# Sums with the real parts first, first products with the high halves first, and weight pieces at other places

**Profiler page.** How to read it: one execution, slowest core, us unless ns; L and a number is a source line. 1 busy time by engine, 2 the same in 40 slices (tenths; PEclk the granted TensorE clock), 3 DMA queues, 4 the chain that set the end, 5 groups by cost and what they waited for, 6 DMA issues and landing times.

```text
span 333.9 us, 5852 instructions; the slowest of 8 cores (326.8 to 333.9 us)
## 1 busy us (share of the span) xinstructions
PE 287.3 (86%) x2030; PEld 171.7 (51%) x2030; DVE 259.2 (78%) x492; ACT 215.5 (65%) x550; POOL 48.0 (14%) x41
## 2 busy tenths in 40 slices
PE   0047499999999899899899899996799899999896
PEld 0047384564765655656556556644444344455452
DVE  6999787988998898899789889785966576549341
ACT  6989545289897797886986985777563655312100
POOL 7476000000005013022031050000000000022000
PEclk9999988999999999999999999999799999999999
DMA  7999929935524926916907800940186997000011
GB/s 99 234 261 185 269 74 236 339 109 157 122 70 134 288 83 160 299 49 171 318 18 208 300 0 0 353 152 3 67 310 188 314 331 301 0 0 2 0 54 74
DMA packets 11405, 52.85 MB, mean 158 GB/s; under 512 B 1648, under 2 KB 2288, under 8 KB 9328
## 3 DMA queue, kind: packets, MB, share of 16 engines
q1 hardware_dynamic: 10080, 49.29, 47.0%
q0 software_dynamic: 1152, 3.15, 6.2%
q10 hardware_dynamic: 144, 0.04, 0.1%
HBM read 54.57 MB, written 1.05 MB: 167 GB/s over the span
## 4 chain that ended last, share of the span: by engine, by line
DVE 36%; PE 24%; issue 18%; ACT 15%; DMA 5%; DVEq 0%; ACTq 0%
PE bank L1051 11%; DVE group L575 9%; ACT work L843 6%; DVE work L940 4%; DMA stage<-in_wo 4%; ACT work L885 3%; DVE work L926 3%; DVE group L639 2%; PE bank L1085 2%; PE bank L1087 2%; PE bank L1086 2%; PE bank L718 2%; ACT group L634 2%; PE bank L720 1%; PE bank L719 1%
## 5 line engine op out<-in xcount | busy, mean ns | idle before, releaser
L718 PE MATMUL bank<-group,x_high 128*128 128x256 f16 (+1 forms) x256 | 84.1, 329 | 0.2
L719 PE MATMUL bank<-group,x_high 128*128 128x256 bf16 (+1 forms) x256 | 84.0, 328 | 0.0
L720 PE MATMUL bank<-group,x_low 128*128 128x256 f16 (+1 forms) x256 | 84.0, 328 | 0.0
L1051 PE MATMUL bank<-group,oT 128*128 128x512 f16 (+1 forms) x256 | 58.4, 387 | 3.8 <-DVE work L926 2.2
L575 DVE TENSOR_TENSOR group<-stage,group 128x1536 bf16<-128x1536 f32 x28 | 48.5, 1752 | 0.0
L1051 PEld LDWEIGHTS bank<-group,oT 128*128 128x128 bf16 x256 | 25.0, 99 | 35.6 <-issue 8.2
L553 ACT ACTIVATE group<-stage 128x1536 f16<-128x1536 f32 x24 | 36.2, 1509 | 0.0
L639 DVE TENSOR_TENSOR group<-stage,group 128x2048 bf16<-128x2048 f32 x12 | 27.4, 2289 | 10.3 <-ACT group L634 10.2
L718 PEld LDWEIGHTS bank<-group,x_high 128*128 128x128 f16 x256 | 25.1, 98 | 19.5 <-issue 7.2
L720 PEld LDWEIGHTS bank<-group,x_low 128*128 128x128 f16 x256 | 25.2, 98 | 16.9 <-issue 1.5
L634 ACT ACTIVATE group<-stage 128x2048 f16<-128x2048 f32 x12 | 23.0, 1915 | 15.9 <-DMA stage<-in_wo 14.0
(11 more groups left out here) (188 smaller groups left out, 528.8 us busy)
## 6 DMA issues: line engine op xcount, KB each, us to landing
stage<-in_wqkv SPq DMA_DIRECT2D x32, 768.0 KB, 10.0
stage<-in_wo SPq DMA_DIRECT2D x12, 1024.0 KB, 7.8
stage<-in_base SPq DMA_DIRECT2D x8, 512.0 KB, 4.9
work<-in_wo SPq DMA_DIRECT2D x4, 1024.0 KB, 13.8
group<-in_wqkv POOLq DMA_DIRECT2D x8, 384.0 KB, 18.5
out_rows<-h_rows SPq DMA_DIRECT2D x4, 256.0 KB, 2.7
stage<-in_ag SPq DMA_DIRECT2D x1, 544.0 KB, 4.2
bias<-in_base_b SPq DMA_DIRECT2D x1, 512.0 KB, 33.5
```

What stands on the lines that cost most here:

```text
L718: mm(out, xh[:, c, tok], wv[0], start=(c == 0), stop=False, skip_group_check=True)
L719: mm(out, xh[:, c, tok], wv[1], start=False, stop=False, skip_group_check=True)
L720: last = mm(out, xl[:, c, tok], wv[0], start=False, stop=(c == KC - 1), skip_group_check=True)
L1051: last = nc.tensor.matmul(Y[t][y][:], m.oT[:, t, head, :], w, start=(head == 0 and part == 0), stop=(head == HEADS - 1 and part == 1))
```

**Timings so far.**

| what | value |
| --- | --- |
| time, median of 3 (lowest to highest) | 334.95 us (334.94 to 335.86) |
| the profiled execution's own time, and its span on the slowest core | 335.75 us, 333.9 us |
| spans of the 8 cores | 326.8 to 333.9 us |
| mean granted clock of TensorE on the 8 cores, share of full speed | 0.966 to 0.980 |
| busy: TensorE, VectorE, ScalarE, GpSimd | 86%, 78%, 65%, 14% |
| TensorE busy in 34:45, 45:62, 62:72 us | 6.22, 16.86, 9.50 us |
| TensorE busy in 264:299, 299:334 us | 35.00, 30.13 us |
| last wait of TensorE for a low half of Wo, before 262.88 us | 0.89 us |

**Task.**

```python
def reference(x, A_abslog, A_phase, Wq, Wk, Wv, Wo, gate_w, base_w, base_b, lora_A, lora_B):
    # tok: h[b, pos, l] = 2 Re sum_n C[b, pos, n] * (A-1)/log(A) * A[pos, n]^l, l = 0..1023, 64 poles n
    h = tok(A_abslog, A_phase, x, 1024)
    # attn: 32 query heads, 8 key/value heads, D = 128; per head the mean of a gated linear scan
    # (softmaxed q and k, decay log_sigmoid(k)/16) and of a causal window attention with rope; then @ Wo
    h = h + attn(layernorm(h), Wq, Wk, Wv, Wo)
    # ffn: x @ base_w.T + base_b, plus the two best of 8 LoRA experts (rank 16)
    h = h + ffn(layernorm(h), gate_w, base_w, base_b, lora_A, lora_B)
    return h
```

**Modification.** Four things move; the arithmetic stays the same.

1. Sums: of each chunk of 8 positions TensorE now takes all the real parts as soon as `g_re` and `fine_re` are there, and then the imaginary parts, each in two halves of 4 positions with the 128 partitions together in one bank. ScalarE copies each half (128 x 256) when it is finished; before, it copied 64 x 512 for the upper and the lower partitions, once the whole chunk was done, and VectorE copied one of the last two.
2. First products: the key/value product of group 0, tile 0 takes all products with `x_high` first, those with `x_low` last. The transposes ahead of it write banks 5 and 3 for tile 1 instead of 2 and 3.
3. Loop: in the even steps ScalarE does the exponentials of k ahead of the copies of the transposes; of the four pieces of a group's weights, the high halves of the second to fourth and the low half of the second are done at other places.
4. Wo: the high and low halves of the first six pieces are done at other places, and one of the early products is one item earlier.

```diff
-WO_TAIL = {(-1, "t"): [(0, 0, 0)], (0, "kvB"): [(0, 0, 1)], (0, "t"): [(0, 1, 0), (0, 1, 1)], (0, "s"): [(0, 2, 0), (0, 2, 1)],
-           (0, "v"): [(0, 3, 0)], (1, "qa"): [(0, 3, 1)], (1, "pt"): [(1, 0, 0), (1, 0, 1)]}
+WO_TAIL = {(-1, "t"): [(0, 0, 0)], (0, "kvB"): [(0, 0, 1), (0, 1, 0)], (0, "t"): [(0, 1, 1)], (0, "s"): [(0, 2, 0), (0, 2, 1)], (0, "v"): [(0, 3, 0)], (1, "qa"): [(0, 3, 1)], (1, "pt"): [(1, 0, 0), (1, 0, 1)]}
...
+        def sums(q, i, w, e, first):
+            for jj in range(PART):
+                j = q * CHUNK + i * PART + jj
+                for hh in range(HH):
+                    last = nc.tensor.matmul(pH(q, i)[own(hh), jj].rearrange("p c a -> p (c a)"), e[own(hh), j, :],
+                                            w[own(hh), j].rearrange("p c a -> p (c a)"), start=(first and jj == 0), stop=not first,
+                                            skip_group_check=True)
+            return last
         for q in range(CHUNKS):
             pe.wait_ge(g_re, q + 1)
+            pe.wait_ge(fine_re, q + 1)
+            positive(pe, m.h_copied, 2 * (q - 1))
+            for i in range(2):
+                sums(q, i, gre, c2, True)
             pe.wait_ge(g_im, q + 1)
-            pe.wait_ge(fine_re, q + 1)
             pe.wait_ge(fine_im, q + 1)
...
+            for i in range(2):
+                sums(q, i, gim, s2, False).then_inc(h_done, 1)
...
+    def copy(act, q, i):
+        act.wait_ge(h_done, 2 * q + i + 1)
+        js = slice(q * CHUNK + i * PART, q * CHUNK + (i + 1) * PART)
+        a(m.hT.rearrange("p a (c j) -> p j c a", c=SEQS)[:, js], pH(q, i), ACT.Copy).then_inc(m.h_copied, 1)
...
-    pX = [[m.bank[2 * t + j][:].rearrange("p (c n) -> p c n", c=4) for j in range(2)] for t in range(TILES)]
+    pX = [[m.bank[i][:].rearrange("p (c n) -> p c n", c=4) for i in both] for both in ((0, 1), (5, 3))]
...
+        def kv_start():
+            out, tok, cols = KVP[:, 0, :], slice(0, P), slice(QW, GW)
+            for i in range(PAIRS):
+                pe.wait_ge(m.kv_split, i + 1)
+                pe.wait_ge(m.x_high, TILES * (i // 2 + 1))
+                for c in range(2 * i, 2 * i + 2):
+                    for part in range(2):
+                        mm(out, xh[:, c, tok], m.Wg[0][part][:, c, cols], start=(c == 0 and part == 0), stop=False, skip_group_check=True)
+            for c in range(KC):
+                pe.wait_ge(m.x_split, TILES * (c // PAIRS + 1))
+                last = mm(out, xl[:, c, tok], m.Wg[0][0][:, c, cols], start=False, stop=(c == KC - 1), skip_group_check=True)
+            last.then_inc(kv_done, 1)
...
-        run([("kvc", None), ("kg", None), ("tc", 1), ("ke", None), ("qe", 0), ("d", None), ("se", 1), ("o", 2)],
+        run([("kvc", None), ("kg", None), ("ke", None), ("tc", 1), ("qe", 0), ("d", None), ("se", 1), ("o", 2)],
...
-            for at, pieces in (((n - 1, "o"), w[:1]), ((n - 1, "se"), w[1:2]), ((n, "kg"), w[2:3]), ((n, "se"), w[3:]), ((n, "o"), aux),):
+            for at, pieces in (((n - 1, "o"), w[:1]), ((n, "kvc"), w[1:2]), ((n, "d"), w[2:3]), ((n, "o"), w[3:]), ((n, "o"), aux),):
                 highs.setdefault(at, []).extend(pieces)
-            for at, pieces in (((n - 1, "qd"), w[:1]), ((n - 1, "sp"), w[1:2]), ((n, "sp"), w[2:3]), ((n, "sp"), w[3:]),):
+            for at, pieces in (((n - 1, "qd"), w[:1]), ((n, "kr"), w[1:2]), ((n, "sp"), w[2:3]), ((n, "sp"), w[3:]),):
...
-        wo_highs = {(STEPS - 2, "kg"): [0], (STEPS - 2, "se"): [1], (STEPS - 1, "tc"): [2], (STEPS - 1, "se"): [3], (STEPS, "tc"): [4], (STEPS, "se"): [5]}
-        wo_lows = {(STEPS - 2, "kr"): [0], (STEPS - 1, "qd"): [1], (STEPS - 1, "sp"): [2], (STEPS, "sm"): [3], (STEPS + 1, "ptm"): [4, 5]}
+        wo_highs = {(STEPS - 2, "kg"): [0], (STEPS - 2, "qe"): [1], (STEPS - 1, "qe"): [2], (STEPS, "kg"): [3], (STEPS, "tc"): [4], (STEPS, "o"): [5]}
+        wo_lows = {(STEPS - 2, "qm"): [0], (STEPS - 2, "qd"): [1], (STEPS, "kr"): [2], (STEPS, "qm"): [3], (STEPS, "sp"): [4], (STEPS + 2, "kr"): [5]}
...
-            tok["copy_dve"](dve, CHUNKS - 1, 1)
```

More of the change, by code:

```diff
@@ L152, in tokens_stage @@
     h_done = sem("h_done")
-    m.h_copied = [sem(f"h_copied{hh}") for hh in range(HH)]
+    m.h_copied = sem("h_copied")
+    PART = CHUNK // 2
     m.tokens_made = g_im
@@ L171, in tokens_stage @@
     own = lambda hh: slice(hh * NST, (hh + 1) * NST)
-    pH = lambda q, hh: m.bank[2 * (q % 2) + hh][own(hh)].rearrange("p (j c a) -> p j c a", j=CHUNK, c=SEQS)
+    pH = lambda q, i: m.bank[2 * (q % 2) + i][:, 0:HALF // 2].rearrange("p (j c a) -> p j c a", j=PART, c=SEQS)
     multP = m.bank[3][:, 0:MC + FINE]
@@ L402, in tokens_stage @@
                 round_coarse=round_coarse, round_fine=round_fine, decay_coarse=decay_coarse, decay_fine=decay_fine,
-                trig_coarse=trig_coarse, trig_fine=trig_fine, keep_powers=keep_powers, copy=copy, copy_dve=copy_dve, vector=vector)
+                trig_coarse=trig_coarse, trig_fine=trig_fine, keep_powers=keep_powers, copy=copy, vector=vector)
 def norm_stage(nc, io, m):
@@ L414, in norm_stage @@
     kept_rows = [sem(f"kept{t}") for t in range(TILES)]
-    m.x_split = x_lo
+    m.x_split, m.x_high = x_lo, x_hi
     TURNS = COARSE // 4
@@ L424, in norm_stage @@
     R = [m.bank[4 + i] for i in range(4)]
-    pX = [[m.bank[2 * t + j][:].rearrange("p (c n) -> p c n", c=4) for j in range(2)] for t in range(TILES)]
+    pX = [[m.bank[i][:].rearrange("p (c n) -> p c n", c=4) for i in both] for both in ((0, 1), (5, 3))]
     half = lambda j: slice(j * HALF, (j + 1) * HALF)
     def rows(pe):
-        for hh in range(HH):
-            pe.wait_ge(m.h_copied[hh], CHUNKS)
+        pe.wait_ge(m.h_copied, 2 * CHUNKS)
         for a in range(COARSE):
@@ L733, in kv @@
                 last.then_inc(kv_done, 1)
+        def kv_start():
[10 more added lines that the diff above has]
+            last.then_inc(kv_done, 1)
         def kv_second(g):
             if g == 0:
-                kv(0, 0)
+                kv_start()
             kv(g, 1)
@@ L1352, in _ @@
             for q in range(CHUNKS):
-                tok["copy"](act, q, 0)
-                if q < CHUNKS - 1:
-                    tok["copy"](act, q, 1)
+                for i in range(2):
+                    tok["copy"](act, q, i)
             for i in range(4):
```

**Forecast.** TensorE was taken to bound the kernel from the first products on, with gains only where it idles: 1.9 + 0.6 + 3.0 = 5.5 us off 334.95, so 329.5; likeliest 330.2 us, range 327.0 to 333.8 us.

**After the run.** Change in run time: -2.4%.

The change makes the kernel faster: 327.31 us in the median of all four executions, 326.88 us without the one of 366.85 us (326.82 us at best), against 334.95 us, a ratio of 0.976 with a 95% interval from 0.973 to 0.979, so about 8.0 us less. Executions in which the cores of one die ran at a lower clock (366.85 us here, 344.26 us of the sums changed alone) are left out of the comparisons.

A forecast was written before the change was run, and what follows sets the result against it.

The forecast's parts named there:

- The sums end about 1.7 us earlier: End of the sums: real parts done first and half copies end them at about 33.6 us instead of 35.31 us.
- 0.2 us for the first products: First products after the sums: taking the high halves first saves TensorE a gap of about 0.2 us.
- The loop gives 0.6 us: Loop: reordered copies and exponentials gain 0.6 us in all, as odd steps still wait for a feed-forward piece's DMA.
- The 5.6 us of idle time: Loop: TensorE was taken to be idle for 5.6 of 134 us.
- The last steps give 3.0 us: Last steps of attention, 7.4 us idle in 206:264: closed gaps and earlier pieces counted at 3 us.
- the wait behind ScalarE's high half: Last steps: the 1.91 us high half goes behind the exponentials, easing a 2.16 us wait; 0.7 us counted.
- the other gaps: Last steps: TensorE fills gaps of 0.5 to 1.3 us, together about 2.3 us.
- The Wo piece for which ScalarE had waited longest: Last steps: the piece keeping ScalarE waiting 5.04 us until 258.50 us should come about 4 us sooner.
- As queued engines seldom give back every term: Whole kernel: allowance that moved the likeliest time from the summed 329.5 us to 330.2 us.
- The way to the other side: Loop and last steps: later ScalarE work and the early low half end at 340 us; slower by over 0.3%: chance 0.07.

**Why the prediction was right in its direction and too small in its size.**

The main cause of the measured gain is the Wo part: with only the weight pieces and products of Wo at their new places, the kernel took 331.66 us beside 337.03 us, 5.4 us less, of about 8.0 us that the whole change gives. In that stage TensorE's idle time fell from 6.3 to 3.7 us, and the same instructions took 2.9 us less because a stretch of half clock (3.4 or 6.8 us at 1.2 GHz on every core) went away with the gaps that had caused it. Nearly all the rest is the sums, which alone gave 1.8 to 2.0 us.

- *The sums end about 1.7 us earlier, with 0.2 us for the first products, and all of it arrives.* Right. The first transpose came 2.1 us earlier, and the sums changed alone gave 1.8 us (335.21 beside 337.03 us), or 2.0 us if their run of 344.26 us is left out. The stretch that holds the first products shrank by 0.5 us (14.4 to 13.9 us). That part did not run alone; in the other runs that had it the stretch was 14.1 us, beside 14.3 to 14.5 us without it, so 0.2 to 0.4 us is the fair reading.
- *The loop gives 0.6 us.* Not seen. It took 137.9 us before and 138.3 us after, and the loop's part alone had a ratio of 1.000. The 5.6 us of idle time that the forecast started from are those of the slowest core. Counted over the loop as in the table, gaps over 0.15 us add up to 5.5 us on that core, but to 0.4 to 2.9 us on the other seven, 0.9 us in the median of all eight; after the change they are 0.0 to 5.1 us, 1.8 us in the median. So there was little to gain, and moving pieces of 1.5 to 1.75 us between places of ScalarE and VectorE gained none of it.
- *The last steps give 3.0 us, by gaps that close and pieces that arrive earlier.* The gaps closed by 2.6 us in all, near the 3.0 us, but by luck in part: the wait behind ScalarE's high half was priced at 0.7 us and gave 1.5 us (2.16 to 0.64 us), the other gaps were priced at 2.3 us and gave 1.1 us. The Wo piece for which ScalarE had waited longest came 5.6 us sooner, where 4 us were forecast. The step that failed is the sum for these last steps: a term was missing from it, the clock. I priced a gap at its own length. The row of windows that I used gave a granted clock of 0.96 over 58 us, which is 0.04 times 58, or 2.3 us of lost clock (1.7 us of it half clock), and I read only the busy time beside it. Measured, the term was 2.9 us in the median over the cores. Without it the stages give 2.1 + 0.5 - 0.4 + 2.6 = 4.8 us, about the 4.75 us between 334.95 and the 330.2 us forecast.
- *As queued engines seldom give back every term, 330.2 us instead of 329.5 us.* Not borne out: the sums and the Wo part, run alone, add up to 7.2 to 7.4 us, and the whole change gives about 8.0 us.
- *The way to the other side, 1 us lost in each of six groups and 1 us in the last steps.* It did not happen: the loop took 0.4 us more in the whole change, not 6 us, and the last steps got shorter.

Is it the gaps that lower the clock? In the kernel before, TensorE worked for 1.60 of 4.50 us on the slowest core, with gaps of 2.16 and 1.33 us, and then its granted clock was 0.52 of full speed over the next 3.5 us; on two other cores the clock was down before the first of the two gaps was over. With nothing changed but 14 useless matmuls in these two gaps, the half clock vanished from all eight cores, and four transposes that take 1.06 us at half clock took 0.60 us. The Trainium skill, page "TensorE: Matmul & The Clock Gate", Part 1, says that TensorE's clock is 1.2 GHz unless recent activity holds it at 2.4 GHz; by that rule the gaps cost more than their length, and both traces agree, with 0.52 behind the gaps before and 1.00 in the same steps after.

Is the clock alone enough? No. With the useless matmuls the kernel gained only 1.5 us (a ratio of 0.9956, 0.993 to 0.998), since TensorE, faster again, then waited 0.96 us for a low half that VectorE delivered no earlier. In the change the low halves come earlier too, so the clock's 2.9 us reach the end. No single move is decisive: with the high half of the third Wo piece back ahead of the exponentials of q the stage took 0.7 us more, with the low halves of the second and third piece back 1.1 us more, and in both the clock stayed up, as each of them leaves the 2.16 us gap shortened. It fell only in kernels with both at their old places and nothing in the gaps. Why the clock's return gave 2.9 us here and 0.7 us of the stage with the useless matmuls is explained by the waits in the rows, but no run took these waits away alone.

**What to carry to other kernels.**

Price a gap of the busiest engine twice: its length, and the slower work behind it if the granted clock in the rows falls there. A window with a granted clock of 0.96 over 58 us hides 2.3 us, so split it until the low stretch and the gap ahead of it stand in rows of their own; here it held two stretches of different kinds, 0.50 and 0.81. Look at more than the slowest core before pricing idle time: in the loop it idled for 5.5 us and the median core for 0.9 us. To find out what such a clock is worth, fill the gap with useless matmuls: if the clock returns and the time hardly moves, the next wait, here VectorE's low half, has to be moved with it. Reordering off-path work in a loop whose main engine is busy 96% of the time gave nothing here; the same care at the loop's end gave 5.4 us.

**What the runs showed of the hardware.**

A granted clock of 0.81, between the two levels, appeared in every profiled execution but that of the whole change, among dense matmuls, for stretches of 3 to 15 us that began within a microsecond of each other, counted from each core's start, on two or all four cores of a die. Windows over the same stretch of the run with one high half back, core 4 and core 3:

```profile
249.50:264.50 15.00, 14.91 (x58) 6.21 (x58) 8.90 (x5) 7.64 (x4) 0.00 (x0) 0.81 1.00 322
265.00:290.00 25.00, 24.89 (x119) 11.72 (x120) 13.42 (x13) 9.22 (x6) 1.33 (x1) 1.00 0.26 90
```

```profile
249.50:264.50 15.00, 15.00 (x71) 6.84 (x70) 10.09 (x5) 8.69 (x5) 0.00 (x0) 1.00 1.00 331
```

And the products with Wo in that stretch on the same two cores (ns at least, median, at most; first and last start):

```profile
L1060 PE MATMUL bank<-group,oT x54: 435/437/438, 249.8 to 264.0; 128*128 128x512 bf16 x27, 128*128 128x512 f16 x27
```

```profile
L1060 PE MATMUL bank<-group,oT x67: 379/379/379, 249.7 to 263.9; 128*128 128x512 f16 x34, 128*128 128x512 bf16 x33
```

In 15 us core 3 did 71 matmuls and core 4 did 58, 0.82 as many; the whole stage took 70.6 us on core 4 and 67.9 us on core 3, 2.7 us apart, and 15.1 us times 0.19 is 2.8 us. Busy time does not show it: both cores read as busy all the time. The Trainium skill, page "TensorE: Matmul & The Clock Gate", Part 1, tells of a current limit of 13/16 of the clock for a whole die once three of its cores run dense matmuls, held while the load lasts. The level agrees (0.81). That it lasts does not: core 4 went on at 1.00 in the next 25 us, busy for 24.89 of them. Nor does it always take the whole die: in the same execution cores 0 and 1 had two stretches of 4.9 us among the products with Wo, and cores 2 and 3 of the same die had none. Its cause was not tested here.

Such a stretch does not always cost time. Core 0 of the kernel before and of the kernel after, behind the decay sum of group 0:

```profile
56.00:70.00 14.00, 14.00 (x84) 8.31 (x83) 11.79 (x20) 5.66 (x23) 0.00 (x0) 0.81 0.95 307
```

```profile
54.00:68.00 14.00, 12.61 (x95) 8.09 (x94) 13.02 (x23) 6.46 (x23) 0.00 (x0) 1.00 0.80 256
```

Before, all eight cores had 0.81 here, for 7.5 to 15.2 us, and after none had it; from the decay sum of group 0 to that of group 1 it was 22.1 us in both. At full clock TensorE idled instead, so this stretch adds nothing to the measured gain. Since its stretches differ from run to run and from chip to chip, a difference of one or two microseconds between two traces can be this alone, and cores without it are the ones to compare.
